# Routing inside the attention loop, and the experts as 31 sorted tiles in three weight streams

## The chip, the cores and the metric

One Trainium2 chip, 8 cores. Each core runs the same program on its own sequence of 2048 tokens; no core talks to another. The time is the device time of the slowest core in microseconds (us). A core has TensorE (PE, matmuls into PSUM), VectorE (DVE), ScalarE (ACT), GpSimd (POOL, which here also issues DMAs) and SyncE (SP, which only issues DMAs), and 16 DMA engines that all queues share.

## The reference

```
x = L0_attn_x                                   # (8, 2048, 1024), one sequence for each core
x = x + delta_net(layernorm(x)) @ Wout          # 16 heads of 64
x = x + moe(layernorm(x))

# delta_net, for each head, over t:  pred = W k_t;  W += beta_t (v_t - pred) k_t^T;  o_t = W q_t
# moe:
logits = xt @ Wg.T + bg                         # 16 experts
top_vals, top_idx = top_k(logits, 2)
rw = softmax(top_vals)
gate, up = xt @ Wgu[e][:, ::2] + b, xt @ Wgu[e][:, 1::2] + b      # 1024 -> 1024 each
gate = min(gate, 7);  up = clip(up, -7, 7)
gated = (up + 1) * gate * sigmoid(1.702 * gate)
out = sum over the two experts of rw * (gated @ Wd[e] + bd[e])
```

A core has 4096 pairs of a token and an expert. Run on the benchmark's inputs, the reference gives between 202 and 312 of them to an expert; on core 2 the sixteen counts are 262, 299, 270, 239, 253, 236, 227, 252, 243, 258, 258, 265, 220, 244, 278 and 292.

## The kernel before, in words

The program is written by hand, one instruction list for each engine, with semaphores between them. Weights lie in DRAM as fp32 and are cast to bf16 by the DMA that loads them (from POOL's queue). The whole x (16 tiles of 128 tokens, fp32) stays in SBUF.

**Attention.** A loop over `i` from -1 to `NT` = 16 handles one tile of 128 tokens per round, as a software pipeline in eleven slots `s` = 0 to 10: the layer norm, beta, K, V and Q projections and the Gram blocks of tile `f` = i + 1 (`ln_sum`, `h_transpose`, `token_proj`, `q_proj`, `k_transpose`, `gram`), the inversion of tile i by repeated squaring (`square`, `apply_power`), and the state update, the output and the output projection of tile i - 1 (`state_read` L487, `solve`, `state_write_and_out`, `out_proj` L609, `residual_x` L869). Each engine runs its part of each slot in the order written. `gram_parts` (L860 to L864) and `residual_x` are DVE's share of slots 8 and 9. POOL copies a part of the normalized tile (L349), for which `beta_proj` (L559) waits.

**Routing.** After the last tile, all engines start over for the second norm, tile by tile in pairs: norm (L928 to L948), store of the normalized tile to DRAM (`h2d`), transpose, logits, some twenty small DVE operations to find the top two, their weights and each token's place in its expert's list, and two indirect DMAs that write the token numbers into a list in DRAM (`idl`, L383). Just before, POOL issues the loads of the first five expert matrices.

**Experts.** Each of 16 experts gets a fixed 512 places (`CAP`), whether used or not. For expert e: 4 indirect gathers of 128 token rows (`hblk`, L406), transposes (L436), 128 matmuls of 512 columns for gate and up (L724, L726), the activation on DVE and ACT, and 4 blocks of 16 matmuls for down (L742) plus two for the bias (L747). Results leave through two staging tiles `outst` (L1058, L1228) to `oed` in DRAM. `gbuf` and `wdbuf` are double, `ubuf` is single; expert weights are three DMAs of 2 MB (bf16), each reading 4 MB of fp32.

**Combination.** For each of 16 tiles two gathers from `oed` (L426) into two buffers, each followed by one DVE multiply-add (L1065), the next gather of a buffer waiting for it; four output stores.

## Time and profile before

| what | value |
|---|---|
| median of 3 runs | 1901.99 us (1894.02 to 1967.83) |
| profiled execution, its own time | 1890.96 us |
| its span on the slowest core (core 2) | 1889.4 us |
| spans of the eight cores | 1857.5 to 1889.4 us |
| PE, DVE, ACT, POOL busy | 70%, 45%, 28%, 12% |
| granted TensorE clock, mean of core 2 | 0.850 |
| HBM read and written | 252.02 MB, 29.41 MB |

Busy time is that of the engine's own instructions. Matmuls are pipelined, so the busy time of one matmul is longer than the distance to the next. The granted clock is a share of 2.4 GHz; 0.5 is 1.2 GHz, which PE also gets while it idles. Bytes of DMAs are counted as written, so a load that casts fp32 to bf16 reads twice as many.

### The profile page before, as it was taken

How to read it: one execution, taken by the hardware profiler on the slowest of the kernel's cores; microseconds unless marked ns; L12 is line 12 of the kernel's file. 1: busy time of each engine (PE TensorE's matmuls, PEld its weight loads, DVE VectorE, ACT ScalarE, POOL GpSimd, SP SyncE). 2: the span in 40 equal slices, each digit the busy share in tenths (PEclk: the TensorE clock that was granted, in tenths of full speed). 3: DMA queues.
4: the chain of work that ended last, by engine and by line, in shares of the span. 5: the costliest groups of instructions: out<-in, count | busy, mean ns of one | idle time of the engine just before them, and what ended most of it. 6: DMA issues, size and time to landing. Idle time of an engine off the chain costs nothing.

```text
span 1889.4 us, 39908 instructions; the slowest of 8 cores (1857.5 to 1889.4 us)
## 1 busy us (share of the span) xinstructions
PE 1331.6 (70%) x16304; PEld 732.1 (39%) x16304; DVE 852.5 (45%) x1832; ACT 529.7 (28%) x1025; POOL 223.0 (12%) x262
## 2 busy tenths in 40 slices
PE   3788888888888601216778978889888889889300
PEld 1555656665565401213333433334333334334100
DVE  2456565655666313643334433344433344434333
ACT  1445545554554301211112221122221122222000
POOL 1010010001001000221011110111110111110132
PEclk8789999999999755557889988899988999989755
DMA  9700000000000195332867778887778787773254
GB/s 174 185 3 3 3 3 3 3 3 3 3 3 3 19 167 72 34 23 45 154 138 139 140 145 157 155 143 135 147 154 158 151 145 143 142 153 71 64 164 150
DMA packets 46192, 174.86 MB, mean 93 GB/s; under 512 B 18880, under 2 KB 18880, under 8 KB 39360
## 3 DMA queue, kind: packets, MB, share of 16 engines
q0 software_dynamic: 17056, 134.35, 39.6%
q1 hardware_dynamic: 28960, 37.95, 7.8%
q8 instruction: 136, 2.23, 0.5%
q14 instruction: 40, 0.33, 0.1%
HBM read 252.02 MB, written 29.41 MB: 149 GB/s over the span
## 4 chain that ended last, share of the span: by engine, by line
PE 54%; DMA 21%; DVE 12%; ACT 5%; another core or an unknown queue 4%; issue 3%; POOL 1%; DVEq 0%; POOLq 0%; SPq 0%
DMA oed<-outst 13%; PE pb L724 12%; PE pb L726 12%; PE pb L742 8%; PE pb L566 5%; DMA hblk<-oed,dst_i 4%; PE pb L574 3%; DMA wq_sb<-wq 2%; PE pb L609 2%; PE pb L453 2%; PE pb L436 2%; PE pb L475 1%; PE pb L461 1%; DVE x_sb L1065 1%
## 5 line engine op out<-in xcount | busy, mean ns | idle before, releaser
L724 PE MATMUL pb<-hfe,gbuf 128*128 128x512 bf16 x1024 | 389.6, 380 | 0.9 <-DVE hfe L1026 0.9
L726 PE MATMUL pb<-hfe,ubuf 128*128 128x512 bf16 x1024 | 389.5, 380 | 0.0
L742 PE MATMUL pb<-wdbuf,gated 128*128 128x512 bf16 x1024 | 259.5, 411 | 129.8 <-DVE outst L1058 120.2
L742 PEld LDWEIGHTS pb<-wdbuf,gated 128*128 128x128 bf16 x1024 | 102.5, 104 | 265.6 <-issue 176.0
L1058 DVE CAST outst<-pb 128x512 bf16<-128x512 f32 x64 | 44.3, 692 | 336.6 <-DMA oed<-outst 209.5
L1218 ACT ACTIVATE sg<-g 128x512 bf16<-128x512 bf16 x128 | 80.6, 629 | 343.1 <-DVE g L1040 334.1
L1228 ACT ACTIVATE outst<-pb 128x512 bf16<-128x512 f32 x64 | 38.2, 597 | 401.2 <-DMA oed<-outst 216.3
L724 PEld LDWEIGHTS pb<-hfe,gbuf 128*128 128x128 bf16 x1024 | 100.4, 98 | 127.2 <-issue 8.8
L726 PEld LDWEIGHTS pb<-hfe,ubuf 128*128 128x128 bf16 x1024 | 100.4, 98 | 119.5 <-issue 1.1
L808 DVE TENSOR_TENSOR tt<-pb,tt 128x512 bf16<-128x512 f32 x160 | 110.1, 688 | 62.8 <-PE pb L475 62.3
L1091 ACT ACTIVATE mm<-pb 128x512 bf16<-128x512 f32 x160 | 95.3, 596 | 148.6 <-PE pb L453 148.0
L1040 DVE TENSOR_SCALAR g<-pb,bgug 128x512 bf16<-128x512 f32 x128 | 96.2, 751 | 86.3 <-PE pb L724 85.1
L352 POOL TENSOR_TENSOR tt<-mt,idrep 128x512 bf16<-128x512 bf16 x32 | 36.9, 1154 | 527.7 <-DVE mt L862 527.7
L406 POOL DMA_INDIRECT hblk<-h2d,eix_i x64 | 66.8, 1043 | 238.4 <-DMA eix_i<-idl 200.9
L1043 DVE TENSOR_TENSOR g<-g,sg 128x512 bf16<-128x512 bf16 x128 | 54.6, 426 | 89.0 <-ACT sg L1218 86.9
L1049 DVE SCALAR_TENSOR_TENSOR gated<-u,g 128x512 bf16<-128x512 bf16 x128 | 88.7, 693 | 4.5 <-DVE u L1045 0.2
L436 PE MATMUL pb<-id_bf,h_stage 128*128 128x128 bf16 x64 | 8.1, 306 | 116.3 <-DVE h_stage L948 116.3
L566 PE MATMUL pb<-wk_sb,hft 128*128 128x512 bf16 x256 | 80.8, 474 | 8.5 <-DMA wk_sb<-wk 7.9
L1222 ACT ACTIVATE u<-pb,bguu 128x512 bf16<-128x512 f32 x128 | 85.7, 670 | 0.0
L566 PE MATMUL pb<-wv_sb,hft 128*128 128x512 bf16 x256 | 63.8, 394 | 26.0 <-DVE ktok L838 18.7
L453 PE MATMUL pb<-mm,mt 64*64 64x64 bf16 x2560 | 75.5, 197 | 5.7 <-ACT mm L1091 4.8
L1094 ACT ACTIVATE mt<-pb 128x512 bf16<-128x512 f32 x128 | 76.8, 600 | 0.2
(162 smaller groups left out, 1817.9 us busy)
## 6 DMA issues: line engine op xcount, KB each, us to landing
gbuf<-wgate POOLq DMA_DIRECT2D x16, 2048.0 KB, 27.6
wdbuf<-wd POOLq DMA_DIRECT2D x16, 2048.0 KB, 14.1
ubuf<-wup POOLq DMA_DIRECT2D x16, 2048.0 KB, 16.1
oed<-outst SPq DMA_DIRECT2D x64, 256.0 KB, 12.9
out<-x_sb SPq DMA_DIRECT2D x4, 2048.0 KB, 7.5
x_sb<-x SPq DMA_DIRECT2D x1, 4096.0 KB, 33.4
wk_sb<-wk POOLq DMA_DIRECT2D x1, 2048.0 KB, 18.1
wv_sb<-wv POOLq DMA_DIRECT2D x1, 2048.0 KB, 31.3
```

The lines of the kernel that those rows point to most:

```text
L453: mm = pe.matmul(psum[BA][HALF[r], js], cur_t[HALF[r], js], cur[HALF[r], js], start=(j == 0), stop=(j == 7))
L566: mm = pe.matmul(psum[bank][:, :], hft[t % 2][:, dc, 64 * g:64 * g + 128], w[:, dc, g * 512:(g + 1) * 512], start=(dc == 0), stop=(dc == N ...
L724: mg = pe.matmul(psum[j % 2][:, :], gbuf_t[sl][:, dc, j * 128:(j + 1) * 128], hfe_t[sl][:, dc, :], start=(dc == 0), stop=(dc == NC8 - 1))
L726: mu = pe.matmul(psum[2 + j % 2][:, :], ubuf_t[:, dc, j * 128:(j + 1) * 128], hfe_t[sl][:, dc, :], start=(dc == 0), stop=(dc == NC8 - 1))
L742: pe.matmul(psum[4 + dh][:, :], gated[:, fc * CAP + s * 128:fc * CAP + s * 128 + 128], wdbuf_t[sl][:, fc, dh * 512:(dh + 1) * 512], start= ...
L808: ve.tensor_tensor(out=acc, in0=psum[BC][:, :], in1=acc, op=ALU.add)._wait_ge(s_Tm, lvl(t, k, sub) + 1).then_inc(s_Te, 1)
L1040: ve.tensor_scalar(out=g1_scr[pj], in0=psum[pj][:, :], scalar1=bgug_col[sl][:, j:j + 1], scalar2=7.0, op0=ALU.add, op1=ALU.min)._wait_ge(s ...
L1049: ve.scalar_tensor_tensor(out=gated[:, j * CAP:(j + 1) * CAP], in0=u1_scr[pj], scalar=1.0, in1=g1_scr[pj], op0=ALU.add, op1=ALU.mult)._wai ...
L1091: ac.activation(out=mm_[sub][k % 2], in_=psum[BA][:, :], func=AF.Copy)._wait_ge(s_sqa, lvl(t, k, sub) + 1).then_inc(s_ea, 1)
L1094: ac.activation(out=mt_[sub][k % 2], in_=psum[BB][:, :], func=AF.Copy)._wait_ge(s_sqb, lvl4(t, k, sub) + 1).then_inc(s_eb, 1)
L1218: ac.activation(out=s_scr[pj], in_=g1_scr[pj], func=AF.Sigmoid, scale=1.702)._wait_ge(s_g1, n + 1).then_inc(s_sg, 1)
L1222: ac.activation(out=u1_scr[pj], in_=psum[2 + pj][:, :], func=AF.Identity, bias=bguu_col[sl][:, j:j + 1])._wait_ge(s_up, n + 1).then_inc(s_ ...
```

## The change

1. **Routing goes into the attention loop.** The loop runs to i = 18. Round i also does the second norm, transposes and logits of tile i - 2 and the top two, the weights, the places, the expert bias `bd` (as a matmul of the token's expert weights with the table `bd`, two halves of 512 columns) and the scatter of token numbers of tile i - 3. PSUM bank BX is shared with the state's matmuls. A running count per expert takes the place of the prefix matmuls over all earlier tiles. Both norms use `bn_stats`/`bn_aggr` on DVE; ACT's squares are gone. Normalized tiles are stored to `h2d` and 13 of the 16 tiles of x to DRAM (`xsp`), because the weights take their room.
2. **Experts as sorted tiles.** Places are no longer 512 to an expert: each expert owns as many tiles of 256 pairs as it needs, in order, at most 31 in all. About 26 small DVE operations work out which expert each tile has, and lists of row numbers. Tiles past the last used one count as expert 15. The 31 tiles are worked in three streams, each with its own weight buffers (gate and up 4 MB, down 2 MB in bf16): stream 0 takes tiles 0 to 10 up, stream 1 tiles 30 to 21 down, stream 2 tiles 11 to 20 up.
3. **Weights by indirect DMA.** For each tile 8 gathers fetch gate and up and 4 fetch down, each 128 rows of 2048 fp32, cast in flight. Where a tile has the same expert as the one before in its stream, the row numbers are out of bounds and nothing should move. Expert 15 for stream 1 and expert 0 for stream 0 are loaded directly near the end of attention.
4. **Per tile:** 2 gathers of 128 rows, 16 transposes, 128 matmuls of 256 columns, 32 of 512 columns for down; biases of gate and up are picked by DVE from a table; no bias matmuls; four staging tiles instead of two.
5. **Combination:** all 32 gathers have buffers of their own, the 13 stored tiles of x are loaded back at the end of the experts, 16 output stores.

Its core, cut:

```diff
-CAP = 512
+NTL = 31
+EW = 256
...
+            for i in range(-1, NT + 3):
+                f = i + 1
+                if f < NT:
+                    gp.tensor_copy(hft[f % 2][:, :, 128:192], hft[f % 2][:, :, 0:64]
+                                   )._wait_ge(s_hTe, f + 1).then_inc(s_hA, 1)
...
+                if i >= 3:
+                    scatter_ids(i - 3)
+                if i == NT - 3:
+                    gp.wait_ge(d_sp[0], 16 * NLO)
+                    load_gu(1, E - 1)
+                if i == NT - 2:
+                    gp.wait_ge(s_q, 2 * NT)
+                    load_gu(0, 0)
+                    load_dn(0, 0)
+                if i == NT - 1:
+                    gp.wait_ge(s_gr, 4 * NT)
+                    load_dn(1, E - 1)
...
+            def gather_gu(n, h):
+                st_, _, tile = stream_of(n)
+                for q in range(4 * h, 4 * h + 4):
+                    gp.indirect_dma_start(
+                        out=gu_w[st_][:, 2048 * q:2048 * (q + 1)], out_offset=None, in_=wgu_d,
+                        in_offset=IndirectOffsetOnAxis(ap=wpi_i[:, tile * NPC + q:tile * NPC + q + 1], axis=0),
+                        bounds_check=last_piece, oob_is_err=False).then_inc((d_g0, d_g1)[h][st_], 16)
...
+            for n in range(NTL):
+                if n + 2 < NTL:
+                    gp.wait_ge(s_xp, 2 * n + 2)
+                    gather_h(n + 2)
+                if n + 3 < NTL:
+                    gp.wait_ge(s_up, 4 * n + 2)
+                    gather_gu(n + 3, 0)
+                if 1 <= n < NTL - 2:
+                    gp.wait_ge(s_dn, 2 * n)
+                    gather_dn(n + 2)
+                if n + 3 < NTL:
+                    gp.wait_ge(s_up, 4 * n + 4)
+                    gather_gu(n + 3, 1)
...
+            for n in range(NTL):
+                for g in range(4):
+                    if g == 3 and n + 1 < NTL:
+                        x_transpose(n + 1)
+                    gate_up(n, g)
+                    if g < 2 and n >= 1:
+                        down(n - 1, g)
...
+        def stream_of(n):
+            return n % 3, n // 3, (n // 3, NTL - 1 - n // 3, NTA + n // 3)[n % 3]
...
+                    if 2 <= i <= NT + 1:
+                        if s == 0:
+                            r_stats(i - 2)
+                        elif s == 1:
+                            r_aggr(i - 2)
+                        elif s == 4:
+                            r_norm(i - 2)
+                        elif s == 8:
+                            r_logits(i - 2)
+                    if 3 <= i <= NT + 2:
+                        if s == 0:
+                            top_max(i - 3)
...
+                        elif s == 8:
+                            top_counts(i - 3)
+                        elif s == 9:
+                            top_place(i - 3)
+                            add_bias(i - 3, 0)
+                        elif s == 10:
+                            add_bias(i - 3, 1)
...
+            def state_read(t, sub):
+                if sub == 0 and t >= 1:
+                    pe.wait_ge(s_lc, t - 1)
+                    pe.wait_ge(s_bx, max(2 * (t - 2), 0))
```

## Rows read from the trace of the kernel before

**Rows 1.** All cores: span and mean granted clock of the slowest core.
```profile
core 2: 1889.4 us, clock 0.850
```
**Rows 2.** Windows by stage: length, busy us of engines, clock, DMA share, GB/s.
```profile
0.00:62.00 62.00, 23.12 (x166) 13.15 (x168) 16.17 (x40) 9.72 (x20) 7.44 (x19) 0.83 0.97 177
62.00:652.00 590.00, 504.50 (x11887) 351.94 (x11885) 343.95 (x688) 299.65 (x604) 45.20 (x47) 0.93 0.04 13
652.00:870.00 218.00, 35.87 (x578) 30.43 (x576) 90.13 (x438) 27.77 (x81) 42.19 (x51) 0.51 0.56 76
870.00:1769.00 899.00, 768.14 (x3680) 336.54 (x3680) 361.06 (x637) 192.42 (x320) 91.18 (x114) 0.92 0.72 136
1769.00:1889.40 120.40, 0.00 (x0) 0.00 (x0) 41.20 (x32) 0.10 (x1) 36.96 (x32) 0.51 0.44 142
```
**Rows 3.** Waits: who waited for whom, us in total, times, longest.
```profile
DVE outst L1058 <- DMA oed<-outst: 209.5, 21, 13.9
...
PE pb L742 <- DVE outst L1058: 120.2, 15, 10.6
...
DVE h_stage L948 <- DMA h2d<-h_stage: 61.8, 1, 61.8
```
**Rows 4.** Timeline of PE, attention: start, length, instruction, idle before.
```profile
302.20 1.96 PE L574 MATMUL pb<-hft,wq_sb 128*128 128x128 bf16 x32
...
311.51 0.64 PE L600 MATMUL pb<-kq 64*64 64x128 bf16 x16 [0.44 <-ACT kq L1149]
...
319.18 0.41 PE L487 MATMUL pb<-s_bd,kq 128*64 128x128 bf16 x8
...
322.13 0.54 PE L559 MATMUL pb<-wbeta_sb,hft 128*128 128x8 bf16 x16 [1.98 <-POOL hft L349]
```
**Rows 5.** Windows of 8 us: attention slots 8 to 10, loads, experts, combination.
```profile
672.00:680.00 8.00, 0.00 (x0) 0.00 (x0) 0.00 (x0) 0.00 (x0) 0.56 (x1) 0.50 0.99 162
1736.00:1744.00 8.00, 8.00 (x38) 3.63 (x37) 4.73 (x10) 3.15 (x6) 0.00 (x0) 1.00 0.00 1
1800.00:1808.00 8.00, 0.00 (x0) 0.00 (x0) 2.24 (x2) 0.00 (x0) 1.25 (x2) 0.50 0.72 254
312.00:320.00 8.00, 7.11 (x134) 4.25 (x128) 7.96 (x20) 1.91 (x4) 2.31 (x2) 1.00 0.01 3
```
**Rows 6.** Instructions by line and form: busy us, mean ns, idle before.
```profile
L406 POOL DMA_INDIRECT hblk<-h2d,eix_i x64 | 66.8, 1043 | 238.4 <-DMA eix_i<-idl 200.9 <-issue 30.2 <-PE pb L436 7.3
...
L869 DVE TENSOR_TENSOR x_sb<-pb,x_sb 128x512 f32<-128x512 f32 x32 | 22.1, 689 | 14.7 <-PE pb L609 14.7
...
L957 DVE COPY lgt<-pb 128x16 f32<-128x16 f32 x16 | 2.7, 170 | 4.7 <-PE pb L689 4.7
```
**Rows 7.** Timeline of POOL, from the last scatter to the first gather of tokens.
```profile
840.26 0.96 POOL L383 DMA_INDIRECT idl<-tid_i,dst_i  x1 [0.31 <-issue]
...
854.89 1.03 POOL L406 DMA_INDIRECT hblk<-h2d,eix_i  x1 [11.68 <-DMA eix_i<-idl]
```
**Rows 8.** Tile gbuf: its gate matmuls, shortest, median, longest; first and last start.
```profile
L724 PE MATMUL pb<-hfe,gbuf x1024: 378/379/632, 870.5 to 1749.0; 128*128 128x512 bf16 x171
```
**Rows 9.** Timeline of PE in the experts: 48 matmuls apart, then transposes and down.
```profile
1237.64 0.38 PE L726 MATMUL pb<-hfe,ubuf 128*128 128x512 bf16 x1
...
1248.00 0.38 PE L726 MATMUL pb<-hfe,ubuf 128*128 128x512 bf16 x1
1248.21 0.61 PE L436 MATMUL pb<-id_bf,hblk 128*128 128x128 bf16 x8
1248.66 3.62 PE L742 MATMUL pb<-wdbuf,gated 128*128 128x512 bf16 x16
```
**Rows 10.** DMA issues: count, KB each, median us from issue to landing.
```profile
wdbuf<-wd POOLq DMA_DIRECT2D x16, 2048.0 KB, 14.1
```
**Rows 11.** Timeline of the combination: first gather, a DVE pair, output stores.
```profile
1771.91 0.98 POOL L426 DMA_INDIRECT hblk<-oed,dst_i  x1 [68.86 <-DMA oed<-outst]
...
1875.19 2.67 DVE L1065 SCALAR_TENSOR_TENSOR x_sb<-hblk,cwsel,x_sb 128x1024 f32<-128x1024 bf16 x2 [4.24 <-DMA hblk<-oed,dst_i]
```

More of the change, by code:

```diff
@@ L335, in pool_prog @@
+            for j in range(NT):
+                t = (j + NSP) % NT
+                sp.wait_ge(s_y, 2 * j + 2)
+                sp.dma_start(out=out_d[t * 128:(t + 1) * 128, :],
+                             in_=xs(t) if t >= NSP else x_back[t]).then_inc(d_out, 16)
+            sp.wait_ge(d_out, 16 * NT)
         def pool_prog(gp):
@@ L371, in load_u @@
-            def load_u(e):
-                if e >= 1:
-                    gp.wait_ge(s_up, e * 8)
-                gp.dma_start(out=ubuf_t, in_=wup_d[e]).then_inc(d_u, 16)
-            load_gd(0)
-            load_u(0)
-            load_gd(1)
-            gp.wait_ge(d_pre, 16)
-            for tile in range(NT):
-                gp.wait_ge(s_rv, rv(tile, R_DI))
+            gp.memset(run, 0.0).then_inc(s_con, 1)
+            gp.memset(zt, 0.0).then_inc(s_con, 1)
+            gp.memset(epv, 0.0).then_inc(s_con, 1)
@@ new lines, in pe_prog @@
+                    if 2 <= i <= NT + 1 and s == 7:
+                        r_transpose(i - 2)
+                    if 2 <= i <= NT + 2 and s == 8:
+                        r_logits_prefix(i)
+                    if 3 <= i <= NT + 2 and s in (9, 10):
+                        bias_down(i - 3, s - 9)
+            pe.wait_ge(s_idt, 1)
+            for w in range(4):
+                mm = pe.matmul(psbf[BP0][:, 32 * w:32 * w + NTL], idt[0:NTL, 128 * w:128 * (w + 1)],
+                               id_bf[0:NTL, 0:NTL], is_transpose=True, start=(w == 0), stop=(w == 3))
@@ L752, in dve_prog @@
+            x_transpose(0)
+            for n in range(NTL):
+                for g in range(4):
[4 more added lines that the diff above has]
+                        down(n - 1, g)
+            for th in range(2):
+                down(NTL - 1, th)
         def dve_prog(ve):
@@ L772, in dve_prog @@
             ve.wait_ge(s_cst, 3)
-            ssum, ssq, mean, vpe, rstd, mrstd = [colscr[:, i:i + 1] for i in range(6)]
             def heads(ap):
@@ new lines, in out_half @@
+            def out_half(n, th):
+                m = 2 * n + th
+                if m >= 4:
+                    ve.wait_ge(d_oe[m % 4], 16 * (m // 4))
+                ve.tensor_copy(outst[m % 4][:, 0:512], psum[4][:, :])._wait_ge(s_dn, m + 1).then_inc(s_de[0], 1)
+            ve.wait_ge(d_bt, 16)
+            x_keep(0)
+            bias_pick(0)
+            for n in range(NTL):
+                for g in range(4):
+                    if g == 3 and n + 1 < NTL:
+                        x_keep(n + 1)
+                        bias_pick(n + 1)
+                    gate_group(n, g)
+                    if g < 2 and n >= 1:
+                        out_half(n - 1, g)
@@ L1210, in act_prog @@
[L1210 to L1229 removed]
+                    if f + 1 < NT and s == 7:
+                        ln_rstd(f + 1)
@@ new lines, in out_half @@
+            def out_half(n, th):
+                m = 2 * n + th
+                if m >= 4:
+                    ac.wait_ge(d_oe[m % 4], 16 * (m // 4))
+                ac.activation(out=outst[m % 4][:, 512:1024], in_=psum[5][:, :], func=AF.Copy
+                              )._wait_ge(s_dn, m + 1).then_inc(s_de[1], 1)
+            for n in range(NTL):
+                for g in range(4):
+                    up_group(n, g)
+                    if g < 2 and n >= 1:
+                        out_half(n - 1, g)
@@ L1231, in build @@
+            for th in range(2):
+                out_half(NTL - 1, th)
         with nc.Block() as blk:
```

1125 lines of the change are left out of this document (602 added, 523 removed).

## The prediction, on record before the change was run

> **What bounds the kernel now.** I read the spans of the cores first [rows 1]: core 2 sets the time at 1889.4 us, 1.6 below the profiled execution's 1890.96, and all eight cores do the same work. Then the windows by stage [rows 2]. Attention takes 652 us with PE busy 86% of its steady part. The routing takes 218 us in which PE does almost nothing (35.87 us). The experts take 899 us, the combination 120.4 us with no matmul at all. So 338 us lie in two stages that use no engine fully, and these are what the change attacks. In the experts the reader should see two things. PE, at a distance of 0.2158 us between matmuls of 512 columns (10.36 us for 48) [rows 9], needs 128 of them for gate and up (27.6 us) and 4 blocks of about 5 us, some 48 us for an expert, but gets 899 / 16 = 56.2. The rest is the wait for staging tiles: PE waited 120.2 us for the tile that DVE could not free, and DVE 209.5 us for the stores of `outst` [rows 3]. And the DMA engines are busy 72% of that time.
>
> **What DMA costs.** A matrix of 2 MB written (4 MB read) lands in 14.1 us when it is alone [rows 10], and with five of them queued the engines write 162 GB/s at full share [rows 5], 12.9 us for each. I take 13.8, so 41.4 us for one expert. The transfers of 256 KB for tokens cost little: 254 GB/s at a share of 0.72 [rows 5] is 353 GB/s, 0.74 us each; the experts' share of 0.72 less 43 matrices leaves 54 us for 128 of them, 0.42 each [rows 2]. I take 0.65.
>
> **Part 1, attention.** Removed from the loop: ACT's square, no gain, since ACT is busy half the time [rows 2]. In slots 8 to 10 DVE is the bound: 7.96 of 8 us [rows 5]. There the change adds seven small operations at 0.17 (L957) and two additions of 512 columns, 0.69 busy (L869) [rows 6], 0.60 apart: 2.4 us. The second addition also waits for a matmul that waits for the first, about 0.7 us. The new waits of `state_read` (it started at 319.18, [rows 4]) make PE wait for that chain, and behind it in PE's queue stand the transposes, the beta projection and the K projection of the next tile. So 3.1 to 3.3 us reach PE, and 0.5 for 8 transposes and 0.5 for ACT's extra copy ahead of the next squares: 4.3 us in a round. The other additions (statistics, 20 small operations, the norm, some 5.5 us of DVE) lie in slots 0 to 7, where DVE has slack: it is busy 344 of 590 us [rows 2]. If that cover failed they would cost up to 4 us more; if POOL's 2 scatters (2.5 us) run into the copy that PE already waits 1.98 us for [rows 4], up to 2 more. From below, the slack behind the same POOL wait could hide most: 1.5 us. Fourteen rounds (i = 2 to 15) at 4.3 give +60 us (20 to 130).
>
> **Part 2, the routing stage goes.** 218 us disappear, 61.8 of them a wait for a store that stood behind the five matrices [rows 3]. Back come: the last tiles. The old stage, less that wait and its last 30 us, took 126 us for 8 pairs, 15.8 a pair; one tile's chain, now alone in rounds 17 and 18, is about as long, as it is latency. With 6 us more in rounds 15 and 16 and 2 for the clock at half I take 24 (15 to 40). Then the index lists. Before, 30.2 us passed from the last scatter (840.26) to the first gate matmul (870.5) [rows 7, 8]: 11.7 for the scatter to land, 2.9 to load numbers, 15.6 for four blocks. Now 11.7, under which the first 13 small operations hide, 4 for a gather of the list, 1.5 for copies and a transpose, 8 for two blocks: 25 (20 to 35). The first expert matmul thus comes at 652 + 60 + 24 + 25 = 761 instead of 870.5. The direct loads of experts 0 and 15 (6 matrices, 83 us) run under rounds 14 to 16, and only stores that nobody waits for soon stand beside them.
>
> **Part 3, the experts.** PE: a matmul of 128 columns, each with its own weights, takes 0.061 us (32 in 1.96 us) [rows 4], one of 512 0.2158. Neither row is 256; the straight line gives 0.1126, the bounds are 0.108 (half) and 0.14. Per tile 128 x 0.1126 = 14.4, down 32 x 0.2158 = 6.9, 16 transposes at 0.056 (0.45 us for 8) [rows 9] = 0.9: 22.2 us; 31 tiles 688 us. The arithmetic is not smaller than before (31 x 256 against 16 x 512 places, 3% less); what goes is the 512-column bias matmuls and the wait for staging, since a tile is reused after 22 us and four staging tiles cover stores as slow as those of now. DVE's 361 and ACT's 192 us for 8192 places [rows 2] are 11.3 and 6.0 us for 256; with the bias table DVE has some 13 of 22. POOL issues 14 indirect DMAs a tile at 0.96 + 0.31 us [rows 7]: 17.8 of 22.2, close but under.
>
> Weights: the counts of core 2 make 24 used tiles, and tiles 24 to 30 count as expert 15. Walking the three streams, a new expert comes at positions 2, 5, 6, 11, 12, 17, 18, 21, 23, 24, 26, 27, 28, 29 and 30: 15 loads of 41.4 us. Up to position 20 they are 290 us against 466 of PE, and each has 2.5 tiles of lead (55 us), so they hide. The last eight don't: 8 x 41.4 and 12 tiles x 2.6 of tokens are 362 us between the middle of position 18 and the down pass of position 30, in which PE has 12.3 x 22.2 = 273 us of work. So 90 us of waiting, and 778 us for the stage instead of 899. Other cores have 14 or 15 loads, more evenly spread, and end 10 to 60 us sooner.
>
> **Part 4, the combination.** From the last matmul 2.9 us to the first gather [rows 11], 3 to land; then POOL's issues 32 x 1.27 = 41, DVE's 32 x 1.34 = 43 [rows 11], and 16.8 MB of gathers and stores at 353 GB/s = 48 us, the longest; 3 for the last store and 3 for what is left of reloading x (6.8 MB, 19 us, begun under the last tile). 60 us (52 to 75) instead of 120.4.
>
> **Sum.** 761 + 778 + 60 = 1599 us of span, 1601 with what lies around it, against 1890.96: 0.847. The median of the three runs is 0.6% above the profiled execution, so I forecast 1610 us. Experiments of this size tell some 2% from no change.
>
> **Rivals.** (a) *The weight gathers are slower than direct loads.* Now a matrix is 512 rows of 8 KB, each a piece of its own, and rows lie 64 KB apart. For it: nothing in the trace gathers rows that are cast. Against: token rows of 2 KB cost at most 0.74 us for 128. At 17 us a matrix the walk above gives 8 x 51 + 31 - 273 = 166 us of waiting and some more in the middle: 1599 + 130 = 1730, 1740 on the median's scale.
> (b) *POOL becomes the bound, and the kernel gets slower.* All weights now hang on POOL's queue, 12 issues a tile, also those that move nothing, and the gathers of tokens stand in line behind them. The trace has 0.96 to 1.04 us for 128 rows whatever their size (4 bytes or 2 KB) [rows 6, 7]; a row of 8 KB with a bounds check and a cast isn't there. If each costs 2.54, a tile takes 33 us, the stage 1023, the kernel 1844 (1856). From 2.66 us on it is slower than before; at 2.9 it is 1950.
> (c) *Rows out of bounds move data, or cost as much.* Then 29 tiles load, 29 x 41.4 + 81 = 1281 us: 2102, slower. Nothing in the trace speaks for it except that no such DMA is in it.
> (d) *PE's clock falls.* Today the experts' dense windows have 1.00 granted on a chip with eight busy cores [rows 5], and 0.92 over the stage with its idle time [rows 2]. If the fuller stage got only 0.85, the mean of the whole run [rows 1], PE would need 688 / 0.85 = 809 us and hide most of the DMA wait: about 840 for the stage, 1665 (1675).
>
> The Trainium skill, "TensorE: Matmul & The Clock Gate", in Part 1 has a limiter that takes a die to 13/16 of the clock once three of its cores run dense matmuls. By that 688 us would be 847, an estimate, and the kernel near 1680; the windows at 1.00 speak against it here. The Trainium skill, "DMA: Bandwidth & Descriptors", section "SWDGE vs HWDGE vs iDMA", says that GpSimd writes its descriptors into SBUF, from which VectorE shuts it out while in its two-port modes. That would raise POOL's price in a stage where DVE is busier, towards (b); the rows of 1.04 us beside a working DVE against 0.96 show little of it.
>
> **Chances.** The forecast with its bounds (1540 to 1690) 0.62; better than that, with attention's addition hidden and matrices at 12 us (stage 730), 0.05; (a) 0.14; (b) 0.10, of which 0.03 faster, 0.02 within 2% and 0.05 slower; (c) 0.03; (d) 0.06. The range 1530 to 1770 leaves out (b), (c) and the ends. Faster by over 2%: 0.90; within: 0.02; slower, with (c): 0.08.
>
> **What would show it.** In the trace after: first gate matmul at 761 (740 to 810); rounds of 41 us instead of 36.9; PE's L-lines of gate and up 0.113 us apart; no wait of DVE for `oed` stores; waits of PE for weights only in the last ten tiles, about 90 us; POOL's DMA_INDIRECT at 1.0 us; the last stage 60 us. Wrong would be waits for weights from the first tiles on (a), POOL without idle time (b), or tiles evenly 41 us long (c).

## The result, and the profile after

The changed kernel takes 1841.84 us (median of 4 runs, 1792.81 to 1904.72), the kernel before beside it 1910.57. In some executions one die (cores 0 to 3, or 4 to 7) is slowed as a whole, so the ratio goes by those without that (1792.81 and 1797.44 us of the changed kernel), and the rows below are from a further profiled one of 1794.59 us. The ratio is 0.9445, interval 0.9368 to 0.9522: 5.5% faster, where 1610 us (15%) had been forecast and 1770 was the end of the range. The direction was right, the size was off by two thirds of the gain.

Three cores of it, span and mean granted clock; before, core 2 was the slowest at 1889.4 [rows 1]:

```profile
core 2: 1732.6 us, clock 0.865
core 3: 1792.8 us, clock 0.856
...
core 5: 1734.9 us, clock 0.856
```

The windows by stage of core 3, the slowest (columns as in [rows 2]; attention up to the round of the first direct load, the rounds with loads and the index lists, experts, combination):

```profile
62.00:679.00 617.00, 493.32 (x10647) 339.49 (x10642) 374.74 (x916) 267.97 (x559) 61.88 (x64) 0.86 0.08 26
679.00:889.00 210.00, 84.83 (x1606) 59.38 (x1606) 75.04 (x227) 40.80 (x81) 36.08 (x47) 0.61 0.72 78
889.00:1727.00 838.00, 728.29 (x5439) 522.70 (x5437) 385.37 (x803) 215.47 (x435) 422.94 (x404) 0.94 0.90 156
1727.00:1793.00 66.00, 0.00 (x0) 0.00 (x0) 41.85 (x33) 0.59 (x1) 34.62 (x32) 0.53 0.84 299
```

The routing stage is gone, but the first expert matmul comes at 888.5 us, 18 us later than before (870.5, [rows 8]) and 127.5 later than forecast. The experts take 838 us (forecast 778), the combination 66 (forecast 60). 127.5 + 60 + 6 is the whole miss of this core: 1599 + 194 = 1793. On the eight cores the first matmul comes at 860 to 889 and the stage takes 789 to 838 us. So two thirds of the miss lie ahead of the experts.

Two views show where to look. POOL's timeline on core 6, around the last scatter: the gather of the list waits 44.49 us for the scatters to land, where POOL waited 11.68 in [rows 7]. From the issue of the last scatter to this gather it is 21.5 to 45.5 us on the eight cores.

```profile
826.13 0.97 POOL L426 DMA_INDIRECT idl<-pay,dst_i  x1 [3.49 <-DVE dst_i L1071]
827.41 0.97 POOL L426 DMA_INDIRECT idl<-pay,dst_i  x1 [0.30 <-issue]
872.87 1.31 POOL L485 DMA_INDIRECT idg<-idl,rid_i  x1 [44.49 <-DMA idl<-pay,dst_i]
```

And the waits of PE during the experts, first on core 5, then on core 3. The 209.5 and 120.2 us of [rows 3] for the stores of `outst` are gone. In their place core 5 waits for tokens, and core 3 also stops in some hundred short pauses, of 0.6 us on average and 1.2 at most, in which it awaits nothing ("issue"). The three numbers are us in total, times and the longest:

```profile
PE pb L526 <- DMA hblk<-h2d,ids_i: 91.3, 9, 19.6
```
```profile
PE pb L526 <- DMA hblk<-h2d,ids_i: 38.4, 4, 13.5
PE pb L846 <- issue: 33.6, 55, 1.2
PE pb L848 <- issue: 27.6, 44, 1.2
```

### The profile page after: what moved, and what is told of

It reads as the page before. It is cut to its first block, busy times and chain, and to the rows that moved or that the text cites. A ratio compares the mean times of both kernels' runs of the same rounds, so it can differ in the third digit from the quotient of the medians.

```text
span 1884.4 us, 43149 instructions; the slowest of 8 cores (1687.8 to 1884.4 us)
## 1 busy us (share of the span) xinstructions
PE 1364.0 (72%) x17860; PEld 942.8 (50%) x17860; DVE 890.1 (47%) x2018; ACT 530.8 (28%) x1091; POOL 567.9 (30%) x574
## 3 DMA queue, kind: packets, MB, share of 16 engines
HBM read 447.05 MB, written 35.80 MB: 256 GB/s over the span
## 4 chain that ended last, share of the span: by engine, by line
PE 55%; another core or an unknown queue 12%; issue 11%; DVE 9%; DMA 6%; ACT 6%; POOL 2%; POOLq 0%; DVEq 0%; ACTq 0%; SPq 0%
PE pb L846 11%; PE pb L848 11%; PE pb L863 10%; PE pb L659 6%; PE pb L667 3%; DMA idl<-pay,dst_i 2%; DMA wq_sb<-wq 2%; PE pb L543 2%; PE pb L526 2%; PE pb L702 2%; PE pb L551 1%; PE pb L565 1%; DVE vch L967 1%; ACT mm L1335 1%
## 5 line engine op out<-in xcount | busy, mean ns | idle before, releaser
L1265 DVE TENSOR_SCALAR g<-pb,bias_f 128x256 bf16<-128x256 f32 x248 | 108.4, 479 | 370.6 <-remote 283.5
L1444 ACT ACTIVATE u<-pb,bias_f 128x256 bf16<-128x256 f32 x248 | 104.1, 471 | 622.4 <-remote 382.4
L848 PE MATMUL pb<-hxT,sa_gu 128*128 128x256 bf16 x704 | 177.6, 293 | 23.3 <-issue 23.3
L846 PE MATMUL pb<-hxT,sa_gu 128*128 128x256 bf16 x704 | 177.5, 293 | 20.7 <-issue 19.4
L848 PE MATMUL pb<-hxT,sb_gu 128*128 128x256 bf16 x640 | 162.4, 295 | 16.5 <-issue 16.3
L846 PE MATMUL pb<-hxT,sb_gu 128*128 128x256 bf16 x640 | 163.1, 295 | 14.4 <-issue 13.8
L848 PE MATMUL pb<-hxT,sc_gu 128*128 128x256 bf16 x640 | 156.0, 288 | 16.5 <-issue 16.5
L846 PE MATMUL pb<-hxT,sc_gu 128*128 128x256 bf16 x640 | 156.5, 287 | 15.0 <-issue 12.9
L461 POOL DMA_INDIRECT sa_gu<-wgu,wpi_i x80 | 87.7, 1096 | 132.2 <-PE pb L848 114.9
L461 POOL DMA_INDIRECT sb_gu<-wgu,wpi_i x80 | 85.8, 1072 | 131.5 <-PE pb L848 114.7
L461 POOL DMA_INDIRECT sc_gu<-wgu,wpi_i x72 | 77.6, 1078 | 117.3 <-PE pb L848 92.7
L846 PEld LDWEIGHTS pb<-hxT,sa_gu 128*128 128x128 bf16 x704 | 73.5, 104 | 44.5 <-issue 30.0
L848 PEld LDWEIGHTS pb<-hxT,sa_gu 128*128 128x128 bf16 x704 | 73.6, 105 | 43.7 <-issue 29.7
L565 PE MATMUL pb<-tt,mm 64*64 64x64 bf16 x2560 | 77.3, 201 | 15.5 <-issue 14.6
```

The costliest lines, as they stand in the source:

```text
L461: gp.indirect_dma_start(out=gu_w[st_][:, 2048 * q:2048 * (q + 1)], out_offset=None, in_=wgu_d, in_offset=IndirectOffsetOnAxis(ap=wpi_i[:, ...
L565: mm = pe.matmul(psum[BC][HALF[r], js], power[HALF[r], js], acc[HALF[r], js], start=(j == 0), stop=(j == 7))
L846: mg = pe.matmul(psum[g % 2 * 2][:, f * EW:(f + 1) * EW], gu_w[st_][:, w0:w0 + 128], rhs, start=first, stop=last)
L848: mu = pe.matmul(psum[g % 2 * 2 + 1][:, f * EW:(f + 1) * EW], gu_w[st_][:, 4096 + w0:4096 + w0 + 128], rhs, start=first, stop=last)
L1265: ve.tensor_scalar(out=g1[b][:, f * EW:(f + 1) * EW], in0=psum[2 * b][:, f * EW:(f + 1) * EW], scalar1=bias_f[n % 2][:, 2 * g + f:2 * g + ...
L1444: ac.activation(out=u1[b][:, f * EW:(f + 1) * EW], in_=psum[2 * b + 1][:, f * EW:(f + 1) * EW], func=AF.Identity, bias=bias_f[n % 2][:, 8 ...
```

## The experiments

Every run had the kernel before beside it. "First matmul" is the first of gate and up, "stage" runs from there to the start of the last down matmul; "changed kernel" without a run's name is the profiled run above.

### What the weight gathers cost

> The changed kernel once more, as the base for the three kernels run with it. Both theories: 1780 to 1890 us, 447 MB read, 194 MB moved on a core, experts' stage (first expert matmul to last) 790 us on core 5 and up to 940 on the slowest core, DMA share near 1.0 between 900 and 1480 us.

It gave 1794.59 us, stages of 789 to 838 us, and the reads and share as expected.

```diff
-BIG = 1.0e6
+BIG = 0.0
```


> The offset that takes the rows of a repeated expert out of bounds is set to 0, so all 29 tiles with gathers load their expert again; the output is the same. Theory A (a row out of bounds is read like any other and only its write is dropped, so it costs the DMA engines nearly the same): time within 3% of the changed kernel, reads stay at 447 MB, only the moved bytes rise, by 12 to 14 expert loads of 6.3 MB, to some 275 MB. Theory B (rows out of bounds cost nothing and each real gather is slow): 12 to 14 loads more at 41 to 50 us, partly under PE: the kernel near 2100 to 2250 us and the reads up by 150 MB or more.

2284.64 us, ratio 1.1975 (1.1835 to 1.2116): slower by a fifth, stages of 1298 to 1315 us. Theory A is dead: if rows out of bounds cost what real ones do, making them real would have changed nothing. The stage also prices a load: 1308 us less 31 x 2.6 for tokens and outputs, over 29 loads, is 42.3 us for an expert. The forecast had 41.4.

```diff
-            ve.tensor_tensor(out=wsame, in0=et[:, 0:NTL], in1=epv, op=ALU.is_equal)._wait_ge(s_ix, 19).then_inc(s_ix, 1)
+            ve.tensor_scalar(out=wsame, in0=epv, scalar1=0.0, scalar2=None, op0=ALU.is_ge)._wait_ge(s_ix, 19).then_inc(s_ix, 1)
```


> Every weight gather from position 3 of the walk on has all of its rows out of bounds (each stream keeps its first expert, so most tiles compute with the wrong weights: the loads are left out, nothing else). Theory A: reads stay near 447 MB and the experts' stage as long as in the changed kernel (790 us on core 5). Theory B: reads fall to 95 to 110 MB, DMA share in the stage to some 0.15, and the stage is PE's own 31 x 22 = 690 us, 100 us or more shorter.

```diff
             for n in range(NTL):
...
-                if n + 3 < NTL:
-                    gp.wait_ge(s_up, 4 * n + 2)
-                    gather_gu(n + 3, 0)
-                if 1 <= n < NTL - 2:
-                    gp.wait_ge(s_dn, 2 * n)
-                    gather_dn(n + 2)
-                if n + 3 < NTL:
-                    gp.wait_ge(s_up, 4 * n + 4)
-                    gather_gu(n + 3, 1)
```


> The same weights as in the run with all rows out of bounds, but the 336 gathers from position 3 on are not issued at all. Both theories: experts' stage 31 x 22 = 680 to 700 us, reads 95 to 110 MB, no wait for tokens. What it tells apart is the step from the run with all rows out of bounds: theory A has it 100 us or more on core 5 and 200 or more on the slowest core; theory B under 10 us; if POOL's issues were the cost, POOL would be seen without idle time in the other run, and not here.

With all rows out the profiled run took 1757.93 us (one execution, so no ratio), without gathers it is 1668.26, ratio 0.8778 (0.8696 to 0.8861). These two and a third, below, take the stage apart, core by core (us):

| stage | core 0 | core 1 | core 2 | core 3 | cores 4 to 7 |
|---|---|---|---|---|---|
| no gathers issued | 703 | 700 | 700 | 697 | 693 to 701 |
| all rows out | 773 | 808 | 732 | 790 | 698 to 702 |
| tokens left out | 745 | 789 | 760 | 806 | 708 to 730 |
| changed kernel | 819 | 815 | 789 | 838 | 796 to 825 |

The run with tokens left out was on another chip than the other three.

PE's own stage is 693 to 703 us; forecast 688. With all rows out, cores 4 to 7 lose nothing, so POOL's 17.8 us of issues a tile are no cost there. But cores 0 to 3 lose 32 to 108 us, with the same tiles and next to no bytes. Windows of 100 us, core 1 and core 5 with all rows out, then core 1 with no gathers:

```profile
1200.00:1300.00 100.00, 90.64 (x687) 64.86 (x686) 47.41 (x98) 26.18 (x53) 58.20 (x55) 0.98 0.17 43
```
```profile
1200.00:1300.00 100.00, 100.00 (x794) 74.41 (x792) 54.18 (x114) 30.90 (x62) 66.79 (x64) 1.00 0.23 54
```
```profile
1200.00:1300.00 100.00, 99.98 (x804) 75.30 (x802) 57.13 (x121) 31.32 (x63) 9.89 (x10) 1.00 0.16 51
```

The reader should see 687 matmuls against 794 and 804, at DMA shares of 0.16 to 0.23. It is not bandwidth: 336 gathers alone hold PE up on that die. More than half of core 1's 108 us are pauses in which PE awaits nothing:

```profile
PE pb L846 <- issue: 33.2, 60, 1.2
PE pb L848 <- issue: 30.7, 51, 2.7
```

It is not always that die. These runs were on one chip; in spills_late (below), on another chip and also with rows of 8 KB, cores 0 to 3 have 0 to 12 us of such pauses (those over 0.3 us) and cores 4 to 7 28 to 65. Core 7 of it:

```profile
PE pb L845 <- issue: 33.2, 47, 2.0
PE pb L843 <- issue: 31.4, 53, 1.3
```

What picks the die stays open. One line of the page misleads. The run with all rows out moved 106.13 MB on a core, nearly as little as without gathers (105.90), yet the page of core 5 has

```profile
HBM read 447.05 MB, written 35.80 MB: 294 GB/s over the span
```

and 447.05 MB is also what the changed kernel and the run with all rows real show, while the run without gathers has 94.73. It counts what the rows would have read.

### What the tokens cost

```diff
             for n in range(NTL):
-                if n + 2 < NTL:
-                    gp.wait_ge(s_xp, 2 * n + 2)
-                    gather_h(n + 2)
```


> The token gathers from tile 2 on are left out (those tiles compute with the tokens of the first two). Theory 1 (PE waits in the stage for tokens that stand in POOL's ring behind an expert's 41 us of gathers): the 90 to 130 us over PE's own 700 shrink to 30 to 60 on cores 4 to 7, and what is left is waits for weights in the last tiles. Theory 2 (the waits for tokens only stand where a wait for weights would come anyway, bandwidth being the bound): the stage stays within 15 us of 790 to 838.

Ratio 0.9274 (0.9223 to 0.9325), 1759.13 us in the profiled run. Cores 5 to 7 drop from 796 to 825 us to 708 to 713, and on core 5 PE's waits for weights add up to 17 us. So theory 1 holds on cores 4 to 7: without the tokens the stage is 86 to 112 us shorter there. From issue to landing a token gather took 29.8 us in the changed kernel's stage and 4.4 with all rows out (both core 5; line: count, median):

```profile
hblk<-h2d,ids_i POOLq DMA_INDIRECT x58, 29.8
```
```profile
hblk<-h2d,ids_i POOLq DMA_INDIRECT x58, 4.4
```

They stand behind up to one expert's 42 us of rows, and are wanted a tile and a half after they are issued (32 to 33 us on core 5 with all rows out, where they land in time).

```diff
-        hblk = [place(f"hblk{i}", D, BF16) for i in range(4)]
+        hblk = [place(f"hblk{i}", D, BF16) for i in range(4)] + [hblk4, em_all.bitcast(BF16)]
...
-                if n + 2 < NTL:
+                if n + 3 < NTL:
                     gp.wait_ge(s_xp, 2 * n + 2)
-                    gather_h(n + 2)
+                    gather_h(n + 3)
```


> Six token tiles instead of four (the two more lie in the router's masks and beside the hidden tiles), so token gathers are issued three tiles ahead instead of two; the output is the same. Theory 1: the stage falls by 30 to 70 us to 740 to 780 and the kernel by as much, 1740 us or less. Theory 2: within 15 us of the changed kernel.

Both half right. Cores 4 to 7 fall to 771 to 785 us, 24 to 54 less, and core 3 stays at 849 and sets the time: ratio 0.9518 (0.9471 to 0.9565), no gain over 0.9445. The trace shows why an earlier issue brings less than leaving the tokens out. On core 5 the waits for tokens fall from 91 us to 5, but 66 us of waits for weights come in their place, the longest of them:

```profile
PE pb L866 <- DMA sb_dn<-wd,wdi_i: 19.6, 4, 7.5
PE pb L866 <- DMA sa_dn<-wd,wdi_i: 17.9, 3, 8.2
```

So tokens were what PE waited for, but mostly because they stood behind weights that were late as well.

```diff
-NPC = 8
-NPD = 4
+NPC = 4
+NPD = 2
-    wgu_d = din("wgu", [E * 128 * NPC, 2048])
+    wgu_d = din("wgu", [E * 128 * NPC, 4096])
```


> The changed kernel with weight rows of 16 KB instead of 8 (4 + 2 gathers a tile instead of 8 + 4), same bytes, same output. If the number of gathers or of rows (also of those out of bounds) holds up PE's instructions on cores 0, 1 and 3, where the stage took 808 and 790 us against 700 with all rows out: their stage falls by 40 to 60 us. If only the bytes count: nothing changes, within 10 us. POOL's issues fall from 17.8 to 10.2 us a tile.

1752.64 us, ratio 0.9207 (0.9098 to 0.9317). Stages of 778, 772, 787 and 769 us on cores 0 to 3: 43 and 69 less on cores 1 and 3; 794, 785, 801 and 801 on the others is 8 to 25 less. The number of rows or gathers counts, as expected. But this run was on the chip of spills_late, so the subtraction core by core mixes two chips. What doesn't are the pauses: every kernel with rows of 8 KB and its gathers has them, above all on one die, also on this chip, and none of those with rows of 16 or 32 KB has more than 3 us on any core.

### What the rounds lose

```diff
-                if i == NT - 3:
-                    gp.wait_ge(d_sp[0], 16 * NLO)
-                    load_gu(1, E - 1)
...
             for n in range(2):
                 gather_h(n)
+            load_gu(0, 0)
+            load_dn(0, 0)
+            load_gu(1, E - 1)
+            load_dn(1, E - 1)
```


> The 24 direct loads of experts 0 and 15 are issued not in rounds 14 to 16 but behind the token gathers of the first two tiles, after the index list has come. Theory 1 (the direct loads hold up the engines' instruction fetch in rounds 14 to 16, which is where the 80 to 115 us between forecast and trace for the last scatter come from): the last scatter at 735 to 750 us on all cores instead of 816 to 853. Theory 2 (the rounds are long for routing's own chain): last scatter stays at 800 or later. For the wait from the last scatter to the list's gather (22 to 45 us): if scatters stand in line behind the loads it becomes 12 us; if scatters are slow to land by themselves it stays above 20. The experts' stage starts with empty weights, so its first 40 us are PE waiting; the total gains only 20 to 60 us.

Last scatter at 775 to 810 instead of 816 to 853 (19 to 54 us sooner), so the direct loads seem to cost the rounds some 40 us. That rests on one trace each, and traces differ: in the first profiled execution of the changed kernel cores 4 and 5 have the last scatter at 775 and 782, and spills_late (below), also without these loads, has it at 818 to 829. In any case 775 to 810 is still 39 to 74 us behind the forecast's 736. The list's gather still comes 23 to 32 us after the last scatter, with nothing else in the ring: the scatters are slow by themselves. The kernel loses the gain at once to the empty start of the stage: 0.9734 (0.9663 to 0.9805).

```diff
-                    gp.dma_start(out=gu_w[st_][:, 2048 * q:2048 * (q + 1)],
-                                 in_=wgu_d[e * 128 * NPC:(e + 1) * 128 * NPC, :].rearrange(
+                    gp.indirect_dma_start(
+                        out=gu_w[st_][:, 2048 * q:2048 * (q + 1)], out_offset=None, in_=wgu_d,
+                        in_offset=IndirectOffsetOnAxis(ap=wpre_i[:, c:c + 1], axis=0),
```


> The same bytes of experts 0 and 15 at the same places, loaded by 24 indirect gathers instead of 24 direct loads; the pieces stand behind POOL's copy of the next round. If it is the form of the load that blocks the instruction fetch (no stall was seen on core 5 while gathers moved 160 to 180 GB/s in the experts' stage): pauses of PE with nothing awaited go away, last scatter at 740 to 770. If any load at a full DMA share blocks it: last scatter stays at 800 to 850. POOL's 24 x 1.27 us cost 10 us at most in either case.

Inconclusive. One execution gave 1802.41 us, within 1% of the changed kernel; in the profile, of another, six of eight cores have the last scatter at 846 to 866 us and two at 785. Nothing speaks for the form of the load as the cause.

```diff
-                if i >= 3:
-                    scatter_ids(i - 3)
...
+            for t in range(NT):
+                scatter_ids(t)
```


> On top of the kernel with late preloads: all 32 scatters of the token ids are issued after the last round instead of two in each. In that kernel rounds are 41 us or 46 to 50, and in the long ones PE pauses 3 to 6 us with nothing awaited, 6 to 18 us after the scatters and the 512 KB spill store. Theory S (the scatters hold up the instruction fetch): rounds of 41 us throughout, the router's last tile 40 us or more earlier (near 735), then 32 x 1.27 = 41 us of issues on POOL. Theory P (the spill stores do it) or another cause: rounds stay at 46 to 50 until 550 us. Landing of the scatters: if each is slow by itself, some 20 to 45 us after the last as now.

One execution of 1977.31 us, too little for a verdict on the time, but the sharpest answer on the rounds. One correction to the edit's description: POOL reaches these scatters as soon as its own loop is through, in round 16, so 24 of them go out at once there, from 658 to 687 us on core 5. Before that point every round that would have had scatters is 40 to 42 us on every core. POOL's copy of each round, first two of the changed kernel, 50.4 us apart, then of this one, 41.0 apart (both core 5):

```profile
411.39 0.61 POOL L433 COPY hft<-hft 128x512 bf16<-128x512 bf16 x1 [1.98 <-ACT hft L1356]
...
461.75 0.61 POOL L433 COPY hft<-hft 128x512 bf16<-128x512 bf16 x1 [1.98 <-ACT hft L1356]
```
```profile
377.21 0.61 POOL L433 COPY hft<-hft 128x512 bf16<-128x512 bf16 x1 [4.55 <-ACT hft L1354]
418.22 0.61 POOL L433 COPY hft<-hft 128x512 bf16<-128x512 bf16 x1 [4.65 <-ACT hft L1354]
```

Inside that long round PE of the changed kernel stops for 6.53 us, awaiting nothing. The pause begins 10 us after the scatters of 407.17 and 408.44:

```profile
424.55 0.64 PE L551 MATMUL pb<-mt,mm 64*64 64x64 bf16 x16 [6.53 <-issue]
```

Such long stops are not all of it: on core 5, from 310 to 600 us, the granted clock is 0.83, and 0.91 where the scatters don't hurt (ids_64_bytes, below). Nor does every pair of scatters cost: rounds 4 to 12 of the changed kernel are 41.4 to 53.9 us, and 9 of the 72 on the eight cores are at most 42.5.

```diff
-                if 1 <= t <= NSP:
-                    sp.wait_ge(s_bx, 2 * t)
+            for t in range(1, NSP + 1):
+                sp.wait_ge(s_bx, 2 * t)
```


> On top of the kernel with late preloads: the 13 stores of x of 512 KB are issued after the last round instead of one in each. Theory P: rounds of 41 us throughout and the last scatter at 735 to 745. Theory S or another: rounds unchanged, last scatter at 775 to 810; the stores then run while POOL waits for the scatters, so the list comes no sooner.

One execution of 1870.06 us; rounds stay at 47 to 52 us until 560, last scatter at 818 to 829. The rounds are no shorter, so theory P is out. Theory S had forecast 775 to 810 for the last scatter and missed it; why it comes later than in preload_late stays open.

### Where the price of a scatter lies

```diff
-                if i == NT - 3:
+                if i == NT:
                     gp.wait_ge(d_sp[0], 16 * NLO)
+                    gp.wait_ge(s_gr, 4 * NT)
+                    load_gu(0, 0)
+                    load_dn(0, 0)
                     load_gu(1, E - 1)
+                    load_dn(1, E - 1)
```


> Wide rows, six token tiles, and the direct loads of experts 0 and 15 issued in round 17 (after the dense rounds), same output. Last scatter 775 to 800 as with late preloads if loads hurt only dense rounds; the list's gather then stands behind the loads (83 us from about 745) at 825 to 840, first expert matmul at 845 to 855 instead of 861 to 889; the stage 760 to 790. Kernel 1690 to 1750 us; if the slowest core stays at its 840 us of stage, 1770.

1762.03 us, ratio 0.9206 (0.9083 to 0.933), no better than wide_rows alone: stages of 752 to 778 us, but the list's gather comes 89 to 106 us after the last scatter, behind the loads and the scatters.

```diff
-NPC = 8
-NPD = 4
+NPC = 2
+NPD = 1
```


> Weight rows of 32 KB (2 + 1 gathers a tile) and six token tiles; direct loads and scatters as in the changed kernel; same output. If the count of gathers or rows goes on counting: experts' stage 740 to 760 us on all cores, kernel 1700 to 1730. If rows of 16 KB had already taken all of it: stage 752 to 790 as in the two runs with 16 KB, kernel 1740 to 1760. A risk: four times fewer, four times longer rows spread worse over the 16 engines, and the last rows come late.

1722.95 us, ratio 0.9103 (0.907 to 0.9135). Stages of 743 to 766 us on all cores, the die's difference is gone (core 1 from 1200 to 1300 us: 800 matmuls, where the changed kernel has 696). Six token tiles and the rows are not told apart here.

```diff
-                if i >= 3:
-                    scatter_ids(i - 3)
+                for t in range(0, 13) if i == NT - 1 else [i - 3] if i >= NT else []:
+                    scatter_ids(t)
```


> On top of rows_32kb: no scatters in rounds 3 to 14; those of tiles 0 to 12 (26 x 1.27 = 33 us of POOL) in round 16, the last three as before. Rounds of 41 us up to the first direct load, so the last scatter 50 to 60 us sooner than in rows_32kb, some 765 to 790, if the burst costs no more than one or two pauses; the kernel 40 to 60 us faster than rows_32kb. If the burst holds PE up for as long as the separate scatters did, no gain.

1785.2 us, ratio 0.9431 (0.9328 to 0.9535): 3.6% slower than rows_32kb. Rounds of 41 us up to 626, then the last scatter only at 825 to 896.

```diff
+                if i == NT:
+                    load_gu(0, 0)
+                    load_dn(0, 0)
...
             for n in range(2):
                 gather_h(n)
+            load_gu(1, E - 1)
+            load_dn(1, E - 1)
```


> On top of rows_32kb: expert 0's direct loads in round 17, expert 15's behind the token gathers of the first two tiles. Last scatter at 775 to 810 (as with late preloads); the list's gather 30 to 50 us later (41 us of loads in front of it, begun 20 to 40 us earlier); first expert matmul 830 to 850 instead of 861 to 889. Expert 15's weights then land 41 us after the first matmul, when tile 1 wants them after 22: a stall of 20 to 40 us. So 0 to 25 us faster than rows_32kb.

1751.93 us, ratio 0.9256 (0.9172 to 0.9339), also slower than its base: last scatter at 787 to 805, but the list 62 to 70 us later, and stages 784 to 807.

Both diffs together:

> Both on top of rows_32kb. If their costs are separate they add: last scatter 725 to 750, first expert matmul 790 to 805, kernel 60 to 80 us faster than rows_32kb, 1630 to 1670 us. If one hides the other, it is as fast as the better one of the two.

1839.96 us, ratio 0.9708 (0.967 to 0.9746). The costs add, the gains don't come. But its trace shows what a scatter is. Core 5 of it, with 24 scatters issued from 658 to 688 us, in two windows, then four of PE's rows:

```profile
660.00:700.00 40.00, 2.90 (x58) 2.00 (x52) 0.35 (x1) 1.20 (x2) 21.87 (x23) 0.50 0.17 14
700.00:780.00 80.00, 13.54 (x119) 7.84 (x119) 3.85 (x10) 3.17 (x6) 0.00 (x0) 0.50 0.00 0
```
```profile
683.67 0.39 PE L552 MATMUL pb<-mt,mm 64*64 64x64 bf16 x7 [18.81 <-issue]
691.79 0.21 PE L552 MATMUL pb<-mt,mm 64*64 64x64 bf16 x1 [6.48 <-issue]
701.92 0.21 PE L552 MATMUL pb<-mt,mm 64*64 64x64 bf16 x1 [9.93 <-issue]
...
800.02 0.40 PE L552 MATMUL pb<-mt,mm 64*64 64x64 bf16 x7 [14.33 <-issue]
```

PE, in the dense part of a round, does one to seven matmuls and then stops for 6 to 19 us, and waits for nothing. The profile has the DMA engines at a share of 0.00, moving nothing, and still PE gets through only 119 matmuls in 80 us. But for a few us before 785 it runs again only from 800 us on, 142 us after the first scatter: 5.9 us for each of the 24, or 5.3 if the last pause is not theirs. The landings give the same size. In preload_late the six of the last three tiles are issued from 762.5 us on core 5, and the list's gather comes at 802.0: 6.6 us each. And the kernel before had the price in it, in a group of four that ends with the one of [rows 7], and the load of the numbers that waits for them:

```profile
836.49 0.95 POOL L383 DMA_INDIRECT idl<-tid_i,dst_i  x1 [9.71 <-DVE dst_i L1019]
...
851.98 0.92 SPq L309 DMA_DIRECT2D eix_i<-idl  x2
```

That is 15.5 us for four, 3.9 each. In the rounds, where two are issued every 41 us, work goes on beside them, and they add 0 to 13 us to a round.

```diff
-    idl_d = nc.dram_tensor("idl", [E * REG, 2], BF16, kind="Internal").ap()
+    idl_d = nc.dram_tensor("idl", [E * REG, PW], BF16, kind="Internal").ap()
-                        in_=pay[:, 2 * t:2 * t + 2], in_offset=None).then_inc(d_ids, 16)
+                        in_=pay[:, PW * t:PW * (t + 1)], in_offset=None).then_inc(d_ids, 16)
```


> On top of rows_32kb: each token id is scattered as a row of 64 bytes (4 of it used) instead of 4, the list in DRAM is 2 MB instead of 128 KB, cleared by 16 stores at the start, and its gather brings 31 rows of 16 KB. Same output. If the price of 4.8 us is one of rows of 4 bytes (a write of part of a word that memory must read first): rounds of 41 us throughout, the list's gather 10 to 15 us after the last scatter, first expert matmul 70 to 90 us sooner than in rows_32kb (832 to 892), kernel 1630 to 1660. If it is one of any scattered row: rounds of 41 to 50 as before, landing 22 to 46, kernel within 15 us of 1720.

1627.35 us, ratio 0.8618 (0.8529 to 0.8706). Rounds of 41 to 42 us throughout, the last scatter at 749 to 760, and the landing gone; core 7:

```profile
754.43 0.96 POOL L433 DMA_INDIRECT idl<-pay,dst_i  x1 [0.27 <-issue]
759.74 1.32 POOL L492 DMA_INDIRECT idg<-idl,rid_i  x1 [4.34 <-DVE cmp L1203]
784.75 1.25 POOL L485 DMA_INDIRECT hblk<-h2d,ids_i  x1 [23.69 <-DVE ids_i L1230]
```

The list's gather no longer waits for a DMA at all, but for DVE's arithmetic. What is late next is the list itself, and that is the fix's own price: with PW = 32 it is 31 rows of 16 KB instead of 1 KB, of which a sixteenth is used, and it takes 22.1 to 23.6 us to land, where it took 3.9 to 5.4 in the changed kernel. The direct loads are not in its way; they are through, as the window shows:

```profile
740.00:780.00 40.00, 4.57 (x27) 2.01 (x27) 15.77 (x72) 2.00 (x5) 5.27 (x6) 0.50 0.06 19
```

The count of rows and issues did not change, so the price belonged to rows of 4 bytes. What changed with their width is the distance between them in DRAM, 4 bytes to 64; the two are not told apart. The Trainium skill, "DMA: Bandwidth & Descriptors", "Specifications", has the DMA engines do a read-modify-write on transfers below 512 B. The runs agree that 4 B carry a heavy price. Whether they agree on the bound depends on what is counted: a row of 64 B lies below it and shows no price, but the trace has a scatter as 16 packets, of 32 B with the narrow rows and of 512 B with the wide ones.

> The changed kernel with token ids scattered as rows of 64 bytes, nothing else. If the two causes are separate: last scatter 745 to 760 and the list's gather 5 us later as in ids_64_bytes, first expert matmul 785 to 800 instead of 861 to 889; experts' stage 789 to 838 as in the changed kernel; kernel 1700 to 1740 us, slower cores 0, 1 and 3. If the earlier start is eaten by the stage (weights' bandwidth shared with the other cores at the same time): stage longer and kernel 1750 or more.

The same diff on the changed kernel. Last scatter at 750 to 771 us, first matmul at 788 to 809: about 88 us sooner than in the changed kernel, though the larger list takes back 18. Stages on cores 0 to 3 792 to 814, no longer than on the cores of the changed kernel without pauses (796 to 825). The time, 1711.04 us against 1794.59 for the changed kernel, rests on one execution; so there is no interval.

## Why the prediction was wrong

*The step that failed: the scatter was priced by its issue.* Part 1 put the two scatters in at 2.5 us on POOL and at most 2 on the path, Part 2 took 11.7 us for landing as a constant. A scatter of 4-byte rows in truth holds up what comes after it for 4 to 7 us, PE included. On a middle core the first matmul is 122 us late (883 against 761). The 64-byte rows alone take back 88 of it: some 72 in the rounds (last scatter at 758 instead of 829) and 31 in the landing, less the 18 that their larger list costs. Of the remaining 34, 20 lie between list and first matmul (33 us against 13.3), and these are that larger list and no part of the change; 6 are won, as the landing is 5 us instead of 11.7. What is left of the miss is 22 in the rounds (last scatter at 758 against 736). The direct loads may be the cause: the prediction said that they run "under rounds 14 to 16" at no cost, without naming what pays if they don't, and the round in which the first of them runs takes 47 to 51 us with 64-byte rows, where the rounds before it take 40 to 42. But no run with 64-byte rows moves them, so this is not shown.

*Part 1's own term was right.* 41.0 us a round was forecast from DVE's chain, and without 4-byte scatters beside them rounds 4 to 12 are 39.9 to 42.4 (scatters_late, scatter_burst, ids_64_bytes), where the kernel before has 35.2 to 38.1. The routing chain costs what its instructions cost.

*Part 3, PE.* Right: 693 to 703 us against 688; tiles 21.9 us apart; POOL 1.00 + 0.27 us an issue; no wait for `outst`; 42.3 us an expert against 41.4.

*Part 3, waits.* 90 us for weights in the last ten tiles were forecast on core 2, and its stage measured 789 against 778: nearly the number, by another mechanism, and so luck. By the table core 2 loses 32 us to the gathers as such, 28 more to real weights and 29 to tokens. On core 5 leaving the tokens out takes 86 us off the stage, and 17 us of waits for weights are left. The forecast gave each expert 2.5 tiles of lead, but the tokens, in the same ring, have a tile and a half; with a tile more (deep_tokens) core 5 has 66 us of waits for weights, and 25 of them come in the first 460 us of the stage, where the forecast had those of core 2 all hidden. It also had no term for gathers that hold PE up, which make core 3 the slowest. That is the +60.

*Part 4.* 62 to 68 us against 60.

*The rivals.* None held the cause. (a): a load is 42.3 us, not 51. (b): the price of an issue is 1.27 us (its sum took 13 issues a tile at 2.54, where Part 3 counts 14). (c): rows out of bounds are nearly free; had they not been, the time would be the 2285 us of all rows real, more than that rival's 2102. (d): dense windows have 1.00 granted on core 5,

```profile
1300.00:1400.00 100.00, 100.00 (x823) 76.43 (x821) 57.10 (x122) 32.23 (x66) 68.06 (x66) 1.00 0.99 162
```

with all eight cores in the same stage. The limit to 13/16 (0.81) of the Trainium skill's "TensorE: Matmul & The Clock Gate", Part 1, is not met in this window, as the prediction had expected, but it does occur: the profiled execution of preload_gathered, of 1938.75 us, has it on cores 4 and 5, in the same window on core 5 with 679 matmuls instead of 823.

```profile
1300.00:1400.00 100.00, 100.00 (x679) 70.07 (x677) 49.25 (x103) 26.81 (x55) 57.69 (x53) 0.82 0.96 165
```

With the 4-byte rows gone, the weight rows four times longer and tokens fetched a tile earlier the kernel takes 1627 us, near the forecast's 1610, but not by its terms: there the first matmul is 27 to 38 us late, the stage 12 to 39 us short of the 778, and the combination 5 to 12 us over the 60.

## What to carry to other kernels

Price a DMA twice: by its issue, and by how long it holds up what comes after it; a landing of 11.7 us behind an issue of 0.96 was such a price, in plain sight, and it was read as latency. Where PE or ACT idle with nothing awaited, look at the DMAs issued 5 to 20 us earlier, even at a DMA share of zero, and change one property of them (count, bytes of a row, form) at a time. Then price the fix too: wider rows made the scatter cheap and the list's gather 18 us dearer. In one ring a small transfer waits for what stands ahead of it, so give it lead as the large ones need, and read what the engine waits for once it has that. And compare the cores of a chip with cores of the same chip.

## What the hardware showed that was not expected

- A scatter of 128 rows of 4 bytes to DRAM holds up other work for 3.9 (kernel before) to 6.6 us (preload_late), 5.3 to 5.9 in the burst of 24, with a DMA share of 0.00 to 0.02 in the profile from 700 to 780 us; of 64 bytes, spaced 64 bytes apart, nothing that shows.
- PE's pauses during them are counted as "issue". That its instructions come late, through the same 16 engines (the page lists two small queues of kind "instruction"), would explain them; no run shows it directly. In burst_and_split, core 5, the trace has a packet of 16 KB in the larger of these queues every 4 to 12 us from 500 to 640 us, each taking 0.9 to 1.4 us; in the burst it has one at 661 us that takes 2.2 and one at 759 that takes 5.0, and none between, which may be cause or effect.
- 336 gathers with all rows out of bounds lengthen the stage by 32 to 108 us on cores 0 to 3 and by nothing on cores 4 to 7; on another chip, with 8 KB rows, the pauses are on cores 4 to 7. With a quarter of the gathers and rows they are gone.
- Rows out of bounds are counted in the page's HBM read (447.05 MB) and packets, not in its moved bytes (106.13 MB).
- The granted clock in dense windows of the experts' stage is 1.00 in one execution and 0.81 to 0.82 in another, with the same eight cores at work.
